# A graph layer whose blocks end with their own quad: beta is added in place, and GpSimd makes one more low part

## The chip, the cores and the metric

The kernel runs on the eight cores of one Trainium2 chip, in one launch. The cores exchange nothing: each computes 512 of the 4096 output rows. The metric is the device time in microseconds of the slowest core, so lower is better. Engines are named as in the profile: PE is TensorE's matmul and PEld its weight load, DVE is VectorE, ACT is ScalarE, POOL is GpSimd, and SP issues transfers.

## The reference, cut to what matters

```python
h = relu(layernorm(x))                                   # x is 4096 x 128
inv_deg = 1 / (sum(adj, axis=1) + beta)                  # adj is 4096 x 4096 float32
agg = adj @ h + beta[:, None] * h
x = x + inv_deg[:, None] * agg @ kernel + bias           # first layer
h = relu(layernorm(x))
messages = h @ W_msg + b_msg
gates = sigmoid((messages @ W_q) @ (messages @ W_k).T / sqrt(128) + gate_bias)
aggregated = (gates * adj * adj) @ messages              # second layer
out = relu(concat([h, aggregated], 1) @ W_upd + b_upd)
x = x + layernorm(out) * gamma + beta_ln
```

The second layer of any row needs the messages of all 4096 nodes, so each core computes the first layer for all rows, and the second for its own 512.

## The kernel before, in words

The first layer runs in eight **blocks** of 512 nodes (`W`). A block's work is `adj_t[b]`, 4096 x 512 in float32 (8 MB), in eight **quads** of 512 neighbours, and each quad in two **pairs** of 256; a pair (`k` from 0 to 15, `adj_unit`) is 128 partitions x 1024 values. For every pair TensorE adds to the block's sums in PSUM (`agg_ps`). A *native* pair is multiplied as float32, two products (L450). A *split* pair has been divided into a rounded high part (`tile_hi`, ScalarE, L678) and the remainder, the low part (`tile_lo`, GpSimd L1094 or VectorE L903), and takes six faster products (L433, L434, L437; the third of each three reads the low part). Pairs 14 and 15 are native in every block, all are in block 0, and more in blocks 1 and 2. The table `LO_ON_VECTOR_GATED` says which low parts VectorE makes in blocks 2 to 7, here 3, 7 and 11; GpSimd makes the others.

The adjacency lies in a ring of ten pairs (`RING`). SP may overwrite a place when its low part is made (or its native product done) and its degrees are added (`place_free`). Split pairs have five places for high and low parts (`TILE_RING`).

VectorE sums the degrees, pair by pair, in PSUM (L889, and L886 for the first two pairs), and folds them at the block's end (L896). The term `beta * h` comes in by four 128x128 products with a diagonal matrix of beta (L468, `add_diagonal`), ahead of a block's pairs; ScalarE writes that matrix at pair 8 of the block before (L686). `beta` is added to the degrees in the epilogue (L908).

Each block's **epilogue** runs inside the next two blocks, cut into steps that are hung behind certain pairs by the tables of constants (`ACT_SUMS = 3`, `PE_TURN = 9`, `POOL_RSTD = 8` and so on): ScalarE copies the sums (L697), TensorE projects them (L482, L484), VectorE makes the residual and its statistics (L921, L864, L868), GpSimd the inverse deviation (L1075, L1066), ScalarE the relu (L711), TensorE turns the result (L491) and makes messages (L496), and ScalarE writes the block's messages over its `h` in `msg`. In blocks 2 to 7 the second layer runs in the stream as well: logits (L433 to L437 on `logit_ps`), sigmoid (L757), gates (L955) and `gate_agg_ps` (L541). Each engine works strictly in the order of its own queue.

On core `c` block 0 is the core's own 512 nodes, and the host lays nodes, quads and blocks out in the order c, c+1, ... So block `b`'s own nodes are its quad `b`, pairs `2b` and `2b+1`.

## Time and profile before

| | before |
|---|---|
| median of 3 runs | 309.63 us (309.01 to 310.36) |
| profiled execution | 307.56 us, span 305.7 us on its slowest core |
| spans of the eight cores | 301.8 to 305.7 us |
| PE busy | 288.3 us (94%), 1183 matmuls |
| DVE busy | 259.2 us (85%), 375 instructions |
| POOL busy | 228.9 us (75%), 149 instructions |
| ACT busy | 189.6 us (62%), 293 instructions |
| L468, products with the diagonal | 8.5 us busy, x64 (8 groups) |
| L1094, low parts on GpSimd | 179.2 us, x69 |
| L903, low parts on VectorE | 39.3 us, x20 |

Times count from the start of the span of the slowest core (core 1). One float32 matmul of the program appears as two records, so the four products with a diagonal are x8. The ends of matmuls are modelled and overlap; their starts tell their pace. "Idle before" is the idle time of the engine just before an instruction, with what ended it.

### The profile page before, as it was taken

Reading aid. Unit: us, or ns where it says so; the run is one execution under the profiler, and the core shown is the slowest. Engines: PE = TensorE matmul, PEld = TensorE weight load, DVE = VectorE, ACT = ScalarE, POOL = GpSimd, SP = SyncE. Lnnn points to the kernel's source line nnn. Section 1 sums busy time; section 2 is a strip of 40 time slices with the busy share of each in tenths; the row PEclk is TensorE's granted clock in tenths of the full one; section 3 lists DMA queues with packets and bytes.
Section 4 is the critical chain, followed back from the end, with each engine's and each line's share of the span. In section 5 each row is a group of like instructions: output and inputs, shape, how many; then the busy total and the mean of one; then the engine's idle time right before and its main releaser. Section 6 shows DMA issues by size and latency. Waiting matters only on the chain.

```text
span 305.7 us, 3868 instructions; the slowest of 8 cores (301.8 to 305.7 us)
## 1 busy us (share of the span) xinstructions
PE 288.3 (94%) x1183; PEld 199.2 (65%) x1183; DVE 259.2 (85%) x375; ACT 189.6 (62%) x293; POOL 228.9 (75%) x149
## 2 busy tenths in 40 slices
PE   7689799979999999999999999999999999999991
PEld 7343355646877658766887668765887678866541
DVE  3478977999999995999999997999899989994734
ACT  4555614566576646867499736784597746943740
POOL 3466893999995667978889969979899969950302
PEclk9999799999999999999999999999999999999997
DMA  6999999998689879999799969999899989940001
GB/s 130 328 369 279 343 330 341 317 339 280 225 271 284 272 185 244 193 366 301 184 323 289 346 219 226 285 369 323 250 176 357 340 270 233 311 202 0 0 0 34
DMA packets 18165, 77.46 MB, mean 253 GB/s; under 512 B 2145, under 2 KB 2401, under 8 KB 14946
## 3 DMA queue, kind: packets, MB, share of 16 engines
q1 hardware_dynamic: 16560, 71.97, 74.9%
q10 hardware_dynamic: 1586, 5.26, 7.3%
q8 instruction: 9, 0.15, 0.2%
q14 instruction: 10, 0.08, 0.1%
HBM read 76.96 MB, written 0.26 MB: 253 GB/s over the span
## 4 chain that ended last, share of the span: by engine, by line
PE 60%; DMA 21%; DVE 6%; POOL 4%; ACT 3%; SPq 3%; issue 2%; POOLq 0%; DVEq 0%; ACTq 0%
DMA adj<-in_adj_t 21%; PE agg_ps L450 10%; PE agg_ps L437 9%; PE agg_ps L433 9%; PE agg_ps L434 9%; PE gate_agg_ps L541 8%; POOL tile_lo L1094 3%; DVE deg_ps L889 2%; PE scr L496 2%; PE scr L484 2%; PE logit_ps L433 2%; PE logit_ps L437 2%; PE logit_ps L434 2%; PE agg_ps L468 1%; SPq L390 1%
## 5 line engine op out<-in xcount | busy, mean ns | idle before, releaser
L1094 POOL TENSOR_TENSOR tile_lo<-adj,tile_hi 128x1024 fp32r<-128x1024 f32 x69 | 179.2, 2621 | 30.4 <-ACT tile_hi L678 30.4
L889 DVE TENSOR_TENSOR deg_ps<-deg_ps,adj 128x1024 f32<-128x1024 f32 x112 | 137.4, 1227 | 10.0 <-DMA adj<-in_adj_t 3.0
L678 ACT ACTIVATE tile_hi<-adj 128x1024 fp32r<-128x1024 f32 x89 | 92.8, 1055 | 39.9 <-DMA adj<-in_adj_t 20.5
L433 PE MATMUL agg_ps<-tile_hi,h_hi 128*128 128x512 f32 x178 | 74.9, 421 | 0.0
L450 PE MATMUL agg_ps<-adj,msg 128*128 128x512 f32 x148 | 68.6, 604 | 5.2 <-DMA adj<-in_adj_t 5.2
L437 PE MATMUL agg_ps<-tile_lo,h_hi 128*128 128x512 f32 x178 | 70.0, 393 | 1.6 <-DVE tile_lo L903 1.6
L434 PE MATMUL agg_ps<-tile_hi,h_lo 128*128 128x512 f32 x178 | 69.4, 390 | 0.0
L450 PEld LDWEIGHTS agg_ps<-adj,msg 128*128 128x128 f32 x148 | 27.8, 194 | 36.3 <-issue 28.4
L903 DVE TENSOR_TENSOR tile_lo<-adj,tile_hi 128x1024 fp32r<-128x1024 f32 x20 | 39.3, 1966 | 0.8 <-ACT tile_hi L678 0.8
L437 PEld LDWEIGHTS agg_ps<-tile_lo,h_hi 128*128 128x128 f32 x178 | 33.4, 188 | 10.1 <-DVE tile_lo L903 2.1
L434 PEld LDWEIGHTS agg_ps<-tile_hi,h_lo 128*128 128x128 f32 x178 | 33.5, 188 | 8.6 <-issue 2.4
L433 PEld LDWEIGHTS agg_ps<-tile_hi,h_hi 128*128 128x128 f32 x178 | 33.5, 188 | 8.3 <-issue 2.2
L541 PE MATMUL gate_agg_ps<-gate_adj,msg 128*128 128x512 f32 x48 | 22.6, 592 | 0.0
L664 ACT ACTIVATE msg<-x,agg_sb 128x128 f32<-128x128 f32 x32 | 13.2, 484 | 14.7 <-POOL agg_sb L1066 14.7
L1058 POOL TENSOR_SCALAR ve_sb<-mean_var_sb 128x2 f32<-128x2 f32 x4 | 1.1, 273 | 26.0 <-DVE mean_var_sb L868 25.9
L757 ACT ACTIVATE logit_ps<-logit_ps,rows_sb 128x1024 f32<-128x1024 f32 x14 | 15.0, 1073 | 5.9 <-PE logit_ps L437 5.9
L697 ACT ACTIVATE agg_sb<-agg_ps 128x512 f32<-128x512 f32 x7 | 4.2, 599 | 21.7 <-PE agg_ps L450 21.7
L541 PEld LDWEIGHTS gate_agg_ps<-gate_adj,msg 128*128 128x128 f32 x48 | 9.1, 190 | 11.5 <-issue 11.2
L864 DVE BATCH_NORM_STATS2 agg_sb<-x 128x6 f32<-128x128 f32 x32 | 6.9, 279 | 10.6 <-DMA x<-in_x 10.6
L886 DVE TENSOR_TENSOR deg_ps<-adj 128x1024 f32<-128x1024 f32 x7 | 15.1, 2159 | 0.9
L955 DVE TENSOR_TENSOR gate_adj<-gate_adj,logit_ps 128x1024 f32<-128x1024 f32 x12 | 14.5, 1210 | 0.0
L750 ACT ACTIVATE gate_adj<-gate_adj 128x1024 f32<-128x1024 f32 x12 | 12.6, 1046 | 0.0
(127 smaller groups left out, 340.4 us busy)
## 6 DMA issues: line engine op xcount, KB each, us to landing
adj<-in_adj_t SPq DMA_DIRECT2D x80, 512.0 KB, 12.3
adj<-in_adj_t SPq DMA_DIRECT2D x25, 1024.0 KB, 10.7
gate_adj<-in_adj_t ACTq DMA_DIRECT2D x10, 512.0 KB, 10.1
x<-in_x SPq DMA_DIRECT2D x3, 512.0 KB, 13.9
gate_adj<-in_adj_t SPq DMA_DIRECT2D x2, 512.0 KB, 8.1
x<-in_x SPq DMA_DIRECT2D x2, 256.0 KB, 3.9
w_sb<-in_weights SPq DMA_DIRECT2D x1, 384.0 KB, 15.3
out<-node_a SPq DMA_DIRECT2D x2, 128.0 KB, 1.7
```

Of the source, the lines that this page charges most:

```text
L433: pe.matmul(dst, w_hi, m_hi, start=start, stop=False)
L434: pe.matmul(dst, w_lo, m_hi, start=False, stop=False)
L437: return pe.matmul(dst, w_hi, m_lo, start=False, stop=stop)
L450: mm = pe.matmul(dst, msg[:, c, :], adj_unit(b, k)[:, i, :], start=start, stop=stop)
L541: mm = pe.matmul(gate_agg_ps[:, :], msg[:, c, :], gate_pair(x, pr)[:, i, :], start=c == 0, stop=c == CHUNKS - 1)
L678: act.activation(tile_hi[:, tile_slot(unit), :, :], adj_unit(b, k), ACT.Copy).then_inc(hi_ready, 1)
L757: act.activation(logits_of(m)[:, :, :], logits_of(m)[:, :, :], ACT.Sigmoid, bias=GATE_BIAS, scale=float(F) ** -0.5).then_inc(sig_ready, 1)
L886: dve.tensor_tensor(deg_ps[:, :, :], adj_unit(b, 0), here, ALU.add).then_inc(deg_added, 1)
L889: dve.tensor_tensor(deg_ps[:, :, :], deg_ps[:, :, :], here, ALU.add).then_inc(deg_added, 1)
L903: dve.tensor_tensor(tile_lo[:, s, :, :], adj_unit(b, k), tile_hi[:, s, :, :].bitcast(F32), ALU.subtract).then_inc(lo_vector_ready, 1)
L955: dve.tensor_tensor(gate_pair(x, pr), gate_pair(x, pr), logits_of(m)[:, :, :], ALU.mult).then_inc(gate_ready, 1)
L1094: pool.tensor_tensor(tile_lo[:, s, :, :], adj_unit(b, k), tile_hi[:, s, :, :].bitcast(F32), ALU.subtract).then_inc(lo_pool_ready, 1)
```

## The change

Blocks 2 to 7 take their quads in a turned order, so that a block's own quad comes last, on the native pairs 14 and 15 (`own_place`, `source_quad`); blocks 0 and 1 keep their order, and in block 1 the own pairs 2 and 3 are native already. The products with the diagonal go from blocks 1 to 7. Instead VectorE adds the diagonal to the own quad where it lies in the ring: per own pair one add over 2 x 128 of the 1024 values (`add_diagonal` of VectorE), two pairs ahead of that pair's degrees, one ahead in block 1. TensorE, and the pair's degrees, wait for it. Since beta is then in the degrees too, `inverse_degrees` adds it for block 0 alone. ScalarE writes a block's diagonal at pair 1 of the block itself (block 1's still at pair 8 of block 0). And low part 11 of the blocks 2 to 7 is made by GpSimd.

```diff
-LO_ON_VECTOR_GATED = (3, 7, 11)
+LO_ON_VECTOR_GATED = (3, 7)
+DIAGONAL_AHEAD = {1: 1}
...
-ACT_DIAGONAL = 8
+ACT_FIRST_DIAGONAL, ACT_DIAGONAL = 8, 1
...
+def own_place(b):
+    return b if b < GATED_FROM else QUADS - 1
+
+def source_quad(b, q):
+    return (q + b - own_place(b)) % QUADS
+
+def chunk_at(b, k, i):
+    return source_quad(b, k // 2) * QUAD + k % 2 * PAIR + i
...
+        def own_pair(b, k):
+            return b > 0 and k // 2 == own_place(b)
...
-                        load_unit(b, 2 * q + pr, adj_t[b, q][:, pr * PAIR:(pr + 1) * PAIR, :])
+                        load_unit(b, 2 * q + pr, adj_t[b, source_quad(b, q)][:, pr * PAIR:(pr + 1) * PAIR, :])
...
-                    c = k * PAIR + i
+                    c = chunk_at(b, k, i)
...
                             adj_ready(pe, b, k)
+                            if own_pair(b, k):
+                                pe.wait_ge(diagonal_added, diagonals_added(b, k))
...
-                    if k == 0:
-                        add_diagonal(b)
+                    if k == 0 and b == 0:
+                        first_diagonal()
+                    if k == 0 and b >= 2:
+                        pe.wait_ge(msg_ready, b - 1)
...
-                    if k == ACT_DIAGONAL and b < LAST:
-                        set_diagonal(b + 1)
+                    if b == 0 and k == ACT_FIRST_DIAGONAL:
+                        set_diagonal(1)
+                    if b > 1 and k == ACT_DIAGONAL:
+                        set_diagonal(b)
...
+            def add_diagonal(b, k):
+
+                adj_ready(dve, b, k)
+                dve.wait_ge(diagonal_ready, b + 1)
+                half = k % 2
+                own = adj_unit(b, k).rearrange("p i w -> p (i w)")
+                here = bass.AP(tensor=own.tensor, offset=own.offset + half * PAIR * P,
+                               ap=[own.ap[0], [W + P, PAIR], [1, P]])
+                dve.tensor_tensor(here, here, diagonal[:, half * PAIR:(half + 1) * PAIR, :],
+                                  ALU.add).then_inc(diagonal_added, 1)
...
+                    ahead = DIAGONAL_AHEAD.get(b, 2)
+                    if own_pair(b, k + ahead):
+                        add_diagonal(b, k + ahead)
```

VectorE in the middle of a gated block (6), from the degrees of pair 7 to those of pair 15, before:

```order
L903 TENSOR_TENSOR tile_lo<-adj,tile_hi 128x1024
L889 TENSOR_TENSOR deg_ps<-deg_ps,adj 128x1024 x4
L955 TENSOR_TENSOR gate_adj<-gate_adj,logit_ps 128x1024
L903 TENSOR_TENSOR tile_lo<-adj,tile_hi 128x1024
L889 TENSOR_TENSOR deg_ps<-deg_ps,adj 128x1024 x4
L955 TENSOR_TENSOR gate_adj<-gate_adj,logit_ps 128x1024
```

The same place now (L947 is the low part, L933 the degrees, L1000 the gate product, L914 the new add):

```order
L947 TENSOR_TENSOR tile_lo<-adj,tile_hi 128x1024
L933 TENSOR_TENSOR deg_ps<-deg_ps,adj 128x1024 x4
L1000 TENSOR_TENSOR gate_adj<-gate_adj,logit_ps 128x1024
L933 TENSOR_TENSOR deg_ps<-deg_ps,adj 128x1024
L914 TENSOR_TENSOR adj<-adj,diagonal 128x2x128
L933 TENSOR_TENSOR deg_ps<-deg_ps,adj 128x1024
L914 TENSOR_TENSOR adj<-adj,diagonal 128x2x128
L933 TENSOR_TENSOR deg_ps<-deg_ps,adj 128x1024 x2
L1000 TENSOR_TENSOR gate_adj<-gate_adj,logit_ps 128x1024
```

The second low part of this stretch (pair 11) is gone, and the adds to pairs 14 and 15 stand ahead of the degrees of pairs 12 and 13.

GpSimd between the normalisers of two gated blocks, before and, below it, now:

```order
L1066 TENSOR_TENSOR ve_sb<-ve_sb 128x4
L1094 TENSOR_TENSOR tile_lo<-adj,tile_hi 128x1024 x11
L1075 TENSOR_TENSOR ve_sb<-ve_sb,minus_half 128x4
```

```order
L1114 TENSOR_TENSOR ve_sb<-ve_sb 128x4
L1142 TENSOR_TENSOR tile_lo<-adj,tile_hi 128x1024 x12
L1123 TENSOR_TENSOR ve_sb<-ve_sb,minus_half 128x4
```

One more low part stands in each round of GpSimd, between those of pairs 10 and 12.

## Rows read from the trace of the kernel before

**Rows 1.** The page: TensorE's busy time, and the chain by engine.

```profile
PE 288.3 (94%) x1183; PEld 199.2 (65%) x1183; DVE 259.2 (85%) x375; ACT 189.6 (62%) x293; POOL 228.9 (75%) x149
PE 60%; DMA 21%; DVE 6%; POOL 4%; ACT 3%; SPq 3%; issue 2%; POOLq 0%; DVEq 0%; ACTq 0%
```

**Rows 2.** Windows by block, from 2: length, busy us, clock, DMA share, GB/s.

```profile
77.29:110.54 33.25, 33.25 (x140) 23.59 (x139) 32.25 (x39) 21.34 (x31) 26.35 (x12) 1.00 0.83 256
110.54:146.12 35.58, 35.17 (x152) 25.51 (x151) 31.46 (x37) 23.79 (x33) 28.78 (x13) 1.00 0.96 268
...
213.64:246.83 33.19, 33.19 (x148) 24.82 (x147) 31.17 (x37) 23.97 (x33) 30.08 (x13) 1.00 0.94 281
246.83:280.00 33.17, 33.17 (x149) 24.78 (x147) 28.11 (x36) 22.58 (x29) 22.11 (x10) 1.00 0.70 212
sum 202.71, PE 201.79 PEld 148.11 DVE 186.62 ACT 139.24 POOL 166.94; mean PE 33.63 PEld 24.69 DVE 31.10 ACT 23.21 POOL 27.82
```

**Rows 3.** The chain that ended last, in order: start, us, what; block 6.

```profile
213.60 0.89 PE agg_ps L468 x8
...
230.36 0.28 PE agg_ps L437
```

**Rows 4.** Timeline of GpSimd, block 6: start, us, instruction [idle before <-releaser].

```profile
209.94 3.34 POOL L1094 TENSOR_TENSOR tile_lo<-adj,tile_hi 128x1024 fp32r<-128x1024 f32 x1
215.52 7.08 POOL L1094 TENSOR_TENSOR tile_lo<-adj,tile_hi 128x1024 fp32r<-128x1024 f32 x3 [2.24 <-ACT tile_hi L678]
222.99 3.44 POOL L1094 TENSOR_TENSOR tile_lo<-adj,tile_hi 128x1024 fp32r<-128x1024 f32 x1 [0.38 <-ACT tile_hi L678]
226.39 1.00 POOL L1075 TENSOR_TENSOR ve_sb<-ve_sb,minus_half 128x4 f32<-128x4 f32 x1
227.53 0.20 POOL L1066 TENSOR_TENSOR ve_sb<-ve_sb 128x4 f32<-128x4 f32 x1
227.69 18.44 POOL L1094 TENSOR_TENSOR tile_lo<-adj,tile_hi 128x1024 fp32r<-128x1024 f32 x7
```

**Rows 5.** Timeline of VectorE, block 6.

```profile
219.05 0.16 DVE L908 TENSOR_TENSOR inv_deg<-agg_ps,cols_sb 128x4 f32<-128x4 f32 x1 [0.88 <-PE scr L484]
...
222.94 1.21 DVE L903 TENSOR_TENSOR tile_lo<-adj,tile_hi 128x1024 fp32r<-128x1024 f32 x1
...
230.35 3.20 DVE L903 TENSOR_TENSOR tile_lo<-adj,tile_hi 128x1024 fp32r<-128x1024 f32 x1
...
242.35 1.56 DVE L886 TENSOR_TENSOR deg_ps<-adj 128x1024 f32<-128x1024 f32 x1
```

**Rows 6.** Timeline of ScalarE, block 6.

```profile
213.64 0.60 ACT L697 ACTIVATE agg_sb<-agg_ps 128x512 f32<-128x512 f32 x1 [3.61 <-PE agg_ps L450]
...
222.81 1.27 ACT L686 ACTIVATE diagonal<-ident,cols_sb 128x128 f32<-128x128 f32 x4
```

**Rows 7.** The view of tile `tile_lo`: count, ns min/median/max, first and last start.

```profile
L1094 POOL TENSOR_TENSOR tile_lo<-adj,tile_hi x69: 2352/2402/3439, 50.7 to 269.0; 128x1024 fp32r<-128x1024 f32 x69
```

**Rows 8.** Groups by line and form: count | busy us, mean ns | idle before.

```profile
L1017 DVE TENSOR_TENSOR msgt_lo<-node_b,msgt_hi 128x256 fp32r<-128x256 f32 x2 | 0.9, 426 | 1.3 <-ACT node_b L837 1.3
```

**Rows 9.** Waits of SP's queue: us in total, times, longest.

```profile
SPq L384 <- DVE deg_ps L889: 57.5, 43, 3.5
```

**Rows 10.** Timeline of VectorE, block 1.

```profile
42.81 2.05 DVE L886 TENSOR_TENSOR deg_ps<-adj 128x1024 f32<-128x1024 f32 x1
46.28 2.57 DVE L889 TENSOR_TENSOR deg_ps<-deg_ps,adj 128x1024 f32<-128x1024 f32 x2 [1.42 <-DMA adj<-in_adj_t]
...
51.59 2.54 DVE L903 TENSOR_TENSOR tile_lo<-adj,tile_hi 128x1024 fp32r<-128x1024 f32 x1 [0.81 <-ACT tile_hi L678]
```

**Rows 11.** Timeline of TensorE, block 1.

```profile
66.01 0.50 PE L437 MATMUL agg_ps<-tile_lo,h_hi 128*128 128x512 f32 x1 [1.65 <-DVE tile_lo L903]
```

**Rows 12.** Timeline of ScalarE, end of block 3.

```profile
131.04 1.06 ACT L678 ACTIVATE tile_hi<-adj 128x1024 fp32r<-128x1024 f32 x1 [0.68 <-DMA adj<-in_adj_t]
...
137.36 1.06 ACT L678 ACTIVATE tile_hi<-adj 128x1024 fp32r<-128x1024 f32 x1 [1.90 <-DMA adj<-in_adj_t]
```

More of the change, by code:

```diff
@@ L33 @@
 LN_EPS = 1e-5
-NATIVE = {b: (14, 15) for b in range(BLOCKS)}
+NATIVE = {}
 NATIVE[0] = tuple(range(UNITS))
@@ L40 @@
 NATIVE[2] = (4, 8, 12, 14, 15)
-LO_ON_VECTOR_GATED = (3, 7, 11)
+for _b in range(3, BLOCKS):
+    NATIVE[_b] = (14, 15)
+LO_ON_VECTOR_GATED = (3, 7)
 LO_ON_VECTOR = (5, 10)
+DIAGONAL_AHEAD = {1: 1}
 GROUPS = QUADS
@@ L216, in gnn_kernel @@
         diagonal_used = sem("diagonal_used")
+        diagonal_added = sem("diagonal_added")
         degrees_summed = sem("degrees_summed")
@@ L289, in gnn_kernel, with diagonals_added @@
                 landed_count[b, k] = ring_place, 16 * arrivals[ring_place]
+        def own_pair(b, k):
+            return b > 0 and k // 2 == own_place(b)
+        def diagonals_added(b, k):
+            return PAIR * (b - 1) + k % 2 + 1
         def adj_unit(b, k):
@@ L411, in _ @@
                     if d:
-                        load_quad(b, q, adj_t[b, q])
+                        load_quad(b, q, adj_t[b, source_quad(b, q)])
                 else:
                     for pr in range(2):
-                        load_unit(b, 2 * q + pr, adj_t[b, q][:, pr * PAIR:(pr + 1) * PAIR, :])
+                        load_unit(b, 2 * q + pr, adj_t[b, source_quad(b, q)][:, pr * PAIR:(pr + 1) * PAIR, :])
                 if d in X_LOAD_AFTER_QUAD:
@@ L443, in neighbour_sums @@
                 for i in range(PAIR):
-                    c = k * PAIR + i
-                    start, stop = False, c == CHUNKS - 1
+                    c = chunk_at(b, k, i)
+                    start, stop = b > 0 and k == 0 and i == 0, k == UNITS - 1 and i == PAIR - 1
                     if native(b, k):
@@ L459, in neighbour_sums, with first_diagonal @@
                 mm.then_inc(native_used if native(b, k) else split_used, 1)
-            def add_diagonal(b):
-                if b >= 2:
-                    pe.wait_ge(msg_ready, b - 1)
-                pe.wait_ge(diagonal_ready, b + 1)
-                pe.wait_ge(h_ready, group_of(b * QUAD) + 1)
+            def first_diagonal():
+                pe.wait_ge(diagonal_ready, 1)
+                pe.wait_ge(h_ready, 1)
                 for a in range(QUAD):
-                    mm = pe.matmul(sub(agg_ps[:, b % 2, :], a), msg[:, b * QUAD + a, :], diagonal[:, a, :], start=a == 0,
-                                   stop=False)
+                    mm = pe.matmul(sub(agg_ps[:, 0, :], a), msg[:, a, :], diagonal[:, a, :], start=a == 0, stop=False)
                 mm.then_inc(diagonal_used, 1)
@@ L680, in set_diagonal @@
             def set_diagonal(b):
-                if b:
-                    act.wait_ge(diagonal_used, b)
+                if b == 1:
+                    act.wait_ge(diagonal_used, 1)
+                if b > 1:
+                    act.wait_ge(diagonal_added, PAIR * (b - 1))
                 for a in range(QUAD):
@@ L733, in message_out @@
                     act.wait_ge(h_lo_ready, GROUPS)
-                act.wait_ge(native_used, max(n for n, (b, k) in enumerate(NATIVES) if k // 2 == e) + 1)
+                act.wait_ge(native_used, max(n for n, (b, k) in enumerate(NATIVES) if source_quad(b, k // 2) == e) + 1)
                 act.activation(nodes(msg, e), by_chunk(agg_ps[:, e % 2, :]), ACT.Copy).then_inc(msg_ready, 1)
@@ L881, in add_degrees @@
                 adj_ready(dve, b, k)
+                if own_pair(b, k):
+                    dve.wait_ge(diagonal_added, diagonals_added(b, k))
                 here = adj_unit(b, k)
@@ L906, in inverse_degrees @@
             def inverse_degrees(e, sums):
-                dve.tensor_tensor(inv_deg[:, :], sums, cols_sb[:, e * QUAD:(e + 1) * QUAD],
-                                  ALU.add).then_inc(degrees_summed, 1)
-                dve.wait_ge(degrees_summed, e + 1)
-                dve.reciprocal(inv_deg[:, :], inv_deg[:, :]).then_inc(inv_ready, 1)
+                if e == 0:
+                    dve.tensor_tensor(inv_deg[:, :], sums, cols_sb[:, 0:QUAD], ALU.add).then_inc(degrees_summed, 1)
+                    dve.wait_ge(degrees_summed, 1)
+                    sums = inv_deg[:, :]
+                dve.reciprocal(inv_deg[:, :], sums).then_inc(inv_ready, 1)
                 dve.wait_ge(inv_ready, e + 1)
```

## The prediction

> **What bounds the kernel now.** I read the page first: TensorE is busy 94% of the span, and the chain of waits runs 60% through it and 21% through arriving adjacency [rows 1]. An average over stages says little, so next comes the busy time in windows from one copy of a block's sums to the next, the six windows being blocks 2 to 7, of which four stand here with their sum [rows 2]. From block 2 on TensorE has no idle time worth naming: 201.79 of 202.71 us. A plain block (6 or 7) takes 33.2 us. GpSimd works 30.08 us in block 6 and VectorE 31.17 us. So there are three engines within 10% of each other, and the question for anything taken off TensorE is which of the other two is next.
>
> The answer lies in how the three meet, so I read block 6 engine by engine. GpSimd [rows 4]: after the low part of pair 2 (209.94 + 3.34 = 213.28) it is idle 2.24 us, until ScalarE has rounded pair 4. ScalarE could not, since it stands at the copy of block 5's sums, which waits 3.61 us for block 5's end [rows 6]. Then GpSimd makes parts 4, 5, 6 (7.08 us for three), is idle 0.38 us, makes part 8 (3.44), two small steps of the normaliser (226.39 to 227.73), and then seven parts without a break, 18.44 us: 9, 10, 12, 13 and the next block's 0, 1, 2. TensorE's product of low part 9 starts at 230.36 and is on the chain at 0.28 us where 0.23 is usual [rows 3]: part 9 ended at about 230.1 and TensorE met it with nothing to spare. So GpSimd has 2.24 + 0.38 us of idle time in a block, but its run from pair 4 to part 9 starts at the end of the block before and ends just when TensorE wants it.
>
> The second fact is that GpSimd and VectorE exclude each other. A low part of GpSimd takes 2.40 us as a rule (median in the tile's view, minimum 2.35) and up to 3.44 [rows 7]. Part 8 is such a long one: VectorE made its low part 7 from 222.94 in 1.21 us [rows 5], and part 8, begun at 222.99, took 1.04 us more than the median. The other way round, VectorE's part 11 began at 230.35 and took 3.20 us: it waited for part 10 of GpSimd to end, and part 12 was then late by about 1.0. The add that opens a block's degrees (both operands in SBUF) behaves so as well, 1.56 us at 242.35; the degree adds that read PSUM don't (two in 2.57 us beside work of GpSimd [rows 10]). Part 3 on VectorE fell into GpSimd's idle 2.24 us and delayed nothing.
> The Trainium skill, "SBUF — State Buffer", section "Who interferes with whom", has this as a rule: a VectorE instruction with two SBUF inputs and a GpSimd instruction that reads SBUF take the same port pair, and the first holds it for the whole instruction. By this page the added adds belong to the class that waits, as each has both operands in SBUF.
>
> **The change, part by part.**
> *Taken from TensorE:* seven groups of four products with the diagonal, one ahead of each of the blocks 1 to 7. A group is 0.89 us [rows 3]. Seven make 6.2 us; that is the most that the change can give.
> *Block 1* gives none of it: TensorE there waits 1.65 us for low part 10 of VectorE [rows 10, 11], so what it gains earlier it waits longer. What is added ahead of that on VectorE: add 2, put ahead of the opening degree add (42.81), has to wait for the quad whose degrees start at 46.28, so the opening add goes from 42.81 to some 46.7. It, the second add and the degrees of pairs 2 to 4 then end about 1 us after 51.59, but part 5, which began there, took 2.54 us, since it waited for GpSimd till about 53.05. The delay fits in that wait. Zero, up to +1 if it doesn't.
> *Added on VectorE:* fourteen adds of 128x256 with both operands in SBUF. The nearest row is a subtraction of that size and kind, 0.426 us [rows 8]. Each also waits for the part that GpSimd has in hand, 0 to 2.35 us, and holds GpSimd by 0.27 us (1.04 us of hold for 1024 columns, a quarter of it for 256). One op of 0.16 us an epilogue goes.
> *Moved from VectorE to GpSimd:* part 11 in six blocks. VectorE loses 3.20 us a block, of which 2.0 was waiting. GpSimd gets 2.35 us more.
> *ScalarE's diagonal* (1.27 us, between the rounding of pairs 8 and 9) [rows 6] moves to pair 1 of the same block, ahead of the 3.61 us wait. Nothing there is late, and the rounding of 9 was not what GpSimd waited for: zero. The order of the quads costs and gives nothing: the same bytes in the same pieces.
> *Its wait for its own last pairs:* VectorE adds beta to pair 14 ahead of the degrees of pair 12. Behind it in VectorE's queue stand the degrees of 12 to 15 and the gate product of pair 14; SP's requests wait for degrees too (57.5 us in all [rows 9]). In block 6 this pair is there in time (VectorE now comes 3 us earlier, and then waits at most about 1). In block 3 transfers are late: ScalarE waited at 131.04 for pair 12 and at 137.36 for pair 0 of block 4 [rows 12], so pairs 14 and 15 came in between, about 1.3 us apart, and VectorE stands still until 133 or so instead of 131.
>
> *Now GpSimd's cycle, which decides.* Block 6 before: 30.08 busy + 0.14 of gap inside the normaliser = 30.2. After: + 2.35 (part 11) + 2 x 0.27 (adds) - 1.0 (part 11 no longer holds GpSimd from VectorE) + 1.0 (part 3 no longer meets an idle GpSimd, as its 2.6 us of idle time is used up) = 33.1 us. TensorE's block is now 33.19 - 0.89 = 32.3. So GpSimd is the longer of the two, by 0.8, and the block stays at about 33.2. The same from the side of part 9: parts 11, 13, 0, 1, 2, two opening holds and part 3 end about 0.8 us after the point at which part 4 could start (the copy, then 1.06 of rounding), so part 9 comes 0.8 us later against a TensorE that comes 0.9 earlier and had no slack. The bounds: 32.1 (part 3 still finds a gap; TensorE's 32.3 then rules, gain 0.9) and 34.0 (below, VectorE); I take 33.2, since it is worked out from the rows of the same block.
>
> *Sum.* Block 1: 0. Block 2: GpSimd works 26.35 us there, so the 0.89 is kept: -0.9. Block 3: it has 6.8 us of GpSimd's time free, so -0.9, but + 0.4 for VectorE held by the late pairs. Blocks 4 to 7: 0 each, + 0.4 in block 4 for VectorE entering it late. Behind block 7 nothing changes but the 0.16 us. Together -1.0 us: 306.6 against the profiled execution's 307.56 (span 305.7 + 1.86 around it). The three runs shown have a median 2.07 above that execution; I carry that over: 309.63 - 1.0 = 308.6.
> The Trainium skill, "Perfetto Trace Analysis", section "Optimizing Scalar/DVE Operations", speaks against the move: since the two engines share a read port, moving work between them may not help. Here the trace prices that: part 11 holds the pair for 2.35 us on GpSimd and for about 1.0 on VectorE.
>
> **The rivals.**
> *A, TensorE stays the bound.* The holds would fall in gaps, or parts would end earlier as VectorE makes one fewer. For it: GpSimd's idle 2.6 us is a little more than the 2.35 added, and with part 3 in a gap the cycle is 32.1. Against: the added adds alone use up what is left, and part 9 had no slack. Then blocks 2 to 7 keep 6 x 0.89 = 5.3, or 4.5 with block 3's late pairs: 309.63 - 4.9 = 304.7.
> *B, VectorE becomes the bound, on the slower side.* Place: the five instructions of a block that must catch GpSimd between two parts (opening add, parts 3 and 7, two adds), now that GpSimd has no idle time. VectorE's work without these waits: 33.2 of cycle - 0.88 idle [rows 5] - about 2.9 of waiting (2.0 at part 11, 0.4 each at the opening add and part 3) - 1.21 (part 11 itself) - 0.16 + 0.86 (two adds) = 28.9. It decides from a mean wait of (33.2 - 28.9)/5 = 0.9 us on. A random arrival waits half of 2.35, 1.18: 28.9 + 5.9 = 34.8. Part of this is already hidden, as a late VectorE pushes GpSimd into gaps as well; with half of the 1.6 excess, + 0.8 in blocks 4 to 7 is + 3.2, block 3 gives nothing, block 2 its 0.9: + 2.3, so 311.9. For it: degrees that come later delay the requests for data, in a kernel whose transfers are busy 94% in that block [rows 2]. Against: VectorE is freed of a 3.20 us instruction, the largest in the block.
> *C, the change does not do what it says:* the own pair is added late and TensorE waits at pair 14. VectorE adds it some 6 us ahead of TensorE's turn at 241.5, so this is unlikely; it would look like B.
>
> **How the numbers follow.** Forecast 0.50, A 0.20, B 0.25, C and the rest 0.05. A measurement tells 0.5% (1.55 us) from no change. The forecast's own spread is 306.6 to 310.2: a third of it lies below 308.1 (0.17), the rest within 0.5%. So faster 0.17 + 0.20 = 0.37; slower: B but for a small part, and most of C, 0.25; the same 0.38. For 8 in 10 the range takes in most of both rivals: 305.0 to 312.4.
>
> **What would show it.** Right: GpSimd busy over 32 us in blocks 5 and 6, with no idle piece over 0.5 us; TensorE with idle time of 0.5 to 1 us a block, ended by a low part of GpSimd; blocks 4 to 7 at 33.2 us; the copy of sums at the end of block 3 1.3 to 1.8 us earlier than before, and no further gain after it. Blocks 4 to 7 at 32.3 us with GpSimd idle at pair 4 would show A. Blocks at or over 33.6, VectorE's adds well over 1 us each and the wait of low part 7 on TensorE would show B. A gain in block 1 would refute my reading of part 10 there.

## The result: 1.2% slower, and the profile of the changed kernel

The changed kernel takes 313.3 us (median of 17 runs), the kernel before 309.36 us (17 runs on the same chip). The ratio is 1.0115, 95% interval 1.0087 to 1.0143. Forecast was 308.6 us, and the range, 305.0 to 312.4, did not reach the result. The cores of one die sometimes run at a lower granted clock, which makes an execution some per cent longer, and a ratio compares only executions without this (within 1.5% of the kernel's fastest), which leaves out 3 of the 17 of the changed kernel here and 4 of 12 of the one-add kernel in experiment 5.

The page of after (the profiled execution took 310.11 us, its span 307.8 us, core 7), busy times and then the chain of waits by engine, the two lines that answer to [rows 1]:

```profile
PE 285.9 (93%) x1127; PEld 194.9 (63%) x1127; DVE 259.1 (84%) x376; ACT 190.3 (62%) x293; POOL 236.7 (77%) x155
DVE 29%; DMA 26%; PE 21%; issue 13%; POOL 5%; SPq 3%; ACT 2%; DVEq 0%; POOLq 0%; ACTq 0%
```

TensorE had 60% of the chain before and has 21% now. VectorE went from 6% to 29% with the same busy time. The 56 products are gone (1183 to 1127).

The cores differ much more than before (301.8 to 305.7 us then). Spans of after:

```profile
core 0: 306.4 us, clock 0.986
core 1: 302.0 us, clock 0.985
core 2: 300.0 us, clock 0.986
core 3: 307.2 us, clock 0.990
core 4: 301.9 us, clock 0.997
core 5: 305.0 us, clock 0.988
core 6: 304.9 us, clock 0.996
core 7: 307.8 us, clock 0.982
```

So one core is 1.8 us faster than any core before, and two are over 1 us slower than the slowest. Windows by block show where they part, with the columns of [rows 2]. Core 2, blocks 4, 5 and 6:

```profile
142.57:175.44 32.87, 32.81 (x139) 23.85 (x138) 30.60 (x37) 23.65 (x33) 32.73 (x15) 1.00 0.92 285
175.44:208.33 32.89, 32.82 (x139) 23.86 (x138) 30.64 (x37) 23.63 (x33) 32.74 (x15) 1.00 0.95 288
208.33:241.45 33.12, 32.85 (x139) 23.86 (x138) 30.86 (x37) 23.92 (x34) 32.76 (x15) 1.00 0.92 288
```

The same blocks on core 7:

```profile
143.67:179.12 35.45, 33.00 (x139) 23.88 (x138) 34.47 (x39) 24.18 (x34) 31.13 (x14) 1.00 0.95 277
179.12:212.99 33.87, 32.71 (x139) 23.96 (x138) 32.94 (x38) 23.82 (x34) 31.45 (x14) 1.00 0.94 287
212.99:249.35 36.36, 34.15 (x139) 24.99 (x138) 30.10 (x36) 24.18 (x33) 30.62 (x14) 0.95 0.92 253
```

On core 2 GpSimd (the fifth busy time) works 32.73 of 32.87 us: it is the bound, and the block is 0.3 us shorter than the 33.2 of before. On core 7 GpSimd has idle time again, VectorE (the third) fills 34.47 of 35.45 us of block 4, and block 6 takes 36.36 us with neither of the two full. Block 6 has a cause of its own. Timelines of core 7 (start, us, engine, instruction, idle before), first VectorE, then ScalarE and TensorE:

```profile
235.90 0.43 DVE L914 TENSOR_TENSOR adj<-adj,diagonal 128x256 f32<-128x256 f32 x1 [5.09 <-DMA adj<-in_adj_t]
```

```profile
226.71 1.06 ACT L705 ACTIVATE tile_hi<-adj 128x1024 fp32r<-128x1024 f32 x1 [1.39 <-DMA adj<-in_adj_t]
229.57 1.06 ACT L705 ACTIVATE tile_hi<-adj 128x1024 fp32r<-128x1024 f32 x1 [1.80 <-DMA adj<-in_adj_t]
```

```profile
232.22 1.12 PE L516 MATMUL agg_ps<-ident,node_a 128*128 128x128 f32 x4 [1.97 <-ACT node_a L740]
```

VectorE stood still 5.09 us ahead of the add to pair 14, since that pair had not arrived, and the degrees of pairs 12 to 15 stood behind it in its queue. Yet TensorE waited for nothing of VectorE in this block. But for 0.24 us for GpSimd, what it waited for was ScalarE's relu (L740), 1.97 us: that stood in ScalarE's queue behind two roundings (L705) that had waited 1.39 and 1.80 us for their pairs. After this idle time the granted clock was 0.50 (the 1.2 GHz level) from 232.2 to 234.6 us and 1.00 again from 236, and the products of the block took 34.15 us where the neighbouring blocks have 32.7 to 33.0. So of the 3.2 us over 33.2 some 2.0 are the wait for the relu and some 1.3 the slower clock. The transfers show why the pairs were late, in a window of 216 to 250 us on that core, GB/s in 40 slices:

```profile
GB/s 140 130 116 135 145 145 130 164 173 241 212 361 400 415 414 410 236 140 145 145 193 202 357 414 424 414 299 299 337 294 188 270 333 371 429 410 390 251 207 202
```

The same queue moves 400 GB/s or more in some slices and 116 to 145 in others, with 2 to 9 requests for pairs outstanding throughout. In block 4 of core 7 something else stands out. The waits of core 7 in blocks 4 to 7 (us in total, times, longest):

```profile
ACT tile_hi L705 <- DMA adj<-in_adj_t: 7.9, 5, 1.8
...
DVE adj L914 <- DMA adj<-in_adj_t: 6.7, 2, 5.1
...
PE logit_ps L459 <- DVE gate_adj L1000: 2.8, 2, 1.6
```

The last is a wait that the trace of before does not have on any core: TensorE, about to start the second logits of the block, waits for VectorE's first gate product (L1000), which reads the PSUM tile that the logits overwrite. In TensorE's timeline of block 4, core 7:

```profile
163.80 0.47 PE L459 MATMUL logit_ps<-q_hi,msgt_hi 128*128 128x512 f32 x1 [1.61 <-DVE gate_adj L1000]
```

In the trace of before the gate product of block 6 on core 1 ended at 230.43 (229.22 + 1.21) and the logits began at 231.53: 1.1 us to spare.

```profile
229.22 1.21 DVE L955 TENSOR_TENSOR gate_adj<-gate_adj,logit_ps 128x1024 f32<-128x1024 f32 x1
231.53 0.48 PE L433 MATMUL logit_ps<-q_hi,msgt_hi 128*128 128x512 f32 x1
```

### The profile page after: what moved, and what is told of

The parts are those of the page before. It is cut to its first block, busy times and chain, and to the rows that moved or that the text cites. A ratio compares the mean times of both kernels' runs of the same rounds, so it can differ in the third digit from the quotient of the medians.

```text
span 307.8 us, 3776 instructions; the slowest of 8 cores (300.0 to 307.8 us)
## 1 busy us (share of the span) xinstructions
PE 285.9 (93%) x1127; PEld 194.9 (63%) x1127; DVE 259.1 (84%) x376; ACT 190.3 (62%) x293; POOL 236.7 (77%) x155
## 4 chain that ended last, share of the span: by engine, by line
DVE 29%; DMA 26%; PE 21%; issue 13%; POOL 5%; SPq 3%; ACT 2%; DVEq 0%; POOLq 0%; ACTq 0%
DMA adj<-in_adj_t 19%; DVE deg_ps L933 19%; DMA x<-in_x 7%; PE gate_agg_ps L566 6%; POOL tile_lo L1142 4%; PE agg_ps L478 3%; DVE deg_ps L930 3%; PE agg_ps L463 2%; PE agg_ps L459 2%; PE agg_ps L460 2%; DVE deg_sb L940 2%; SPq L416 1%; DVE stats_sb L895 1%; DVE x L966 1%; DVE gate_adj L1000 1%
## 5 line engine op out<-in xcount | busy, mean ns | idle before, releaser
L1142 POOL TENSOR_TENSOR tile_lo<-adj,tile_hi 128x1024 fp32r<-128x1024 f32 x75 | 186.9, 2524 | 25.4 <-ACT tile_hi L705 25.4
L933 DVE TENSOR_TENSOR deg_ps<-deg_ps,adj 128x1024 f32<-128x1024 f32 x112 | 137.3, 1226 | 6.5 <-DMA adj<-in_adj_t 0.5
L705 ACT ACTIVATE tile_hi<-adj 128x1024 fp32r<-128x1024 f32 x89 | 92.9, 1054 | 42.6 <-DMA adj<-in_adj_t 23.3
L459 PE MATMUL agg_ps<-tile_hi,h_hi 128*128 128x512 f32 x178 | 76.8, 432 | 0.0
L463 PEld LDWEIGHTS agg_ps<-tile_lo,h_hi 128*128 128x128 f32 x178 | 33.4, 188 | 12.3 <-DVE tile_lo L947 3.4
L914 DVE TENSOR_TENSOR adj<-adj,diagonal 128x256 f32<-128x256 f32 x14 | 19.2, 1374 | 13.0 <-DMA adj<-in_adj_t 13.0
L947 DVE TENSOR_TENSOR tile_lo<-adj,tile_hi 128x1024 fp32r<-128x1024 f32 x14 | 24.5, 1749 | 0.0
L459 PE MATMUL logit_ps<-q_hi,msgt_hi 128*128 128x512 f32 x28 | 12.5, 446 | 2.8 <-DVE gate_adj L1000 2.8
L1000 DVE TENSOR_TENSOR gate_adj<-gate_adj,logit_ps 128x1024 f32<-128x1024 f32 x12 | 14.5, 1210 | 0.0
```

The lines of the kernel that those rows point to most:

```text
L459: pe.matmul(dst, w_hi, m_hi, start=start, stop=False)
L463: return pe.matmul(dst, w_hi, m_lo, start=False, stop=stop)
L705: act.activation(tile_hi[:, tile_slot(unit), :, :], adj_unit(b, k), ACT.Copy).then_inc(hi_ready, 1)
L914: dve.tensor_tensor(here, here, diagonal[:, half * PAIR:(half + 1) * PAIR, :], ALU.add).then_inc(diagonal_added, 1)
L933: dve.tensor_tensor(deg_ps[:, :, :], deg_ps[:, :, :], here, ALU.add).then_inc(deg_added, 1)
L947: dve.tensor_tensor(tile_lo[:, s, :, :], adj_unit(b, k), tile_hi[:, s, :, :].bitcast(F32), ALU.subtract).then_inc(lo_vector_ready, 1)
```

## The experiments

Each kernel was timed together with the kernel before on the same chip; "ratio" is against that, with its 95% interval. Windows are read as above. "Data waits" are the waits of ScalarE and VectorE for adjacency pairs in blocks 4 to 7.

**1. Where the add stands.** The theory W was that VectorE's wait for the landing of its own pairs costs; L was GpSimd's load.

```diff
-                    ahead = DIAGONAL_AHEAD.get(b, 2)
+                    ahead = DIAGONAL_AHEAD.get(b, 0)
```

> The changed kernel with one edit: in blocks 2 to 7 VectorE adds beta to pairs 14 and 15 right ahead of the degrees of that same pair, not two pairs ahead, so it waits for no data earlier than it did before the change. Theory W (the early wait for the own pair makes VectorE late wherever data are late, and that lag goes through): all of the loss goes and the gains of blocks 2 and 3 stay, 305 to 308 us against about 309.4 for the kernel before; idle time ahead of the add under 3 us in all, where it was 13.0. Theory L (GpSimd has one part more and VectorE five waits for it a block, rival B of the prediction): nothing changes, 312 to 314 us.

Measured 313.03 us, ratio 1.0157 [1.0122, 1.0193]. VectorE's data waits go to nothing on six cores (1.4 and 0.9 us on the other two), and the loss stays. That does not refute W: experiment 7 shows that this kernel is slow in another way, without any late data. Its complement is the kernel before with that wait and nothing else of the change:

```diff
+                    if b >= 2 and k in (12, 13):
+                        adj_ready(dve, b, k + 2)
```

> The kernel before with only a wait added: in blocks 2 to 7 VectorE waits for the landing of pairs 14 and 15 ahead of the degrees of pairs 12 and 13; nothing is computed in addition. Theory W: this wait alone costs, 2 to 5 us slower than before, in blocks where data are late. Theory L: no change, within 1 us of before. Since low part 11 is still on VectorE here, it comes to the wait about 3 us later than in the changed kernel, so W would see less than the whole 3.5 us.

Measured 308.27 us, ratio 0.9992 [0.9967, 1.0017]. This does not price the wait, as it was hardly ever met. In blocks 2 to 7 VectorE waited for data once, 0.3 us (core 7, block 3); with part 11 still on VectorE it comes there some 3 us later.

**2. Who makes part 11.** First the changed kernel with part 11 on VectorE, then the kernel before with part 11 on GpSimd.

```diff
-LO_ON_VECTOR_GATED = (3, 7)
+LO_ON_VECTOR_GATED = (3, 7, 11)
```

> The changed kernel with low part 11 of blocks 2 to 7 given back to VectorE; the adds stay two pairs ahead. Theory W: VectorE comes to pair 12 about 3 us later and so waits less for pair 14, but what it does wait still goes through: between 309 and 313 us. Theory L: GpSimd has its idle time back, blocks at 32.5 to 33 us, 306 to 308 us.

> The kernel before with only low part 11 of blocks 2 to 7 moved to GpSimd (diagonal still on TensorE). Theory W: no wait for data is added, 308 to 311 us, within 0.5% of the kernel before. Theory L: GpSimd's cycle of some 33 us is the bound and every hold counts: slower by 2 to 5 us.

Measured 313.88 us, 1.0169 [1.0137, 1.0200], and 309.59 us, 1.0046 [1.0021, 1.0072]. With part 11 and the adds, VectorE is the bound: block 5 of core 5 lasts 35.13 us, VectorE works 34.20 of it and GpSimd 30.52. In the kernel before, moving part 11 makes GpSimd the bound at 33.4 us a block, 0.2 over before, and this is nearly the cycle that the prediction worked out. So the move of part 11 is the smaller part of the loss, and the adds are likely to be worse without it (1.0169 against 1.0115, measured on two chips, with intervals that just touch).

**3. Without the adds, and with adds that don't meet GpSimd.** The first leaves beta out of blocks 1 to 7. The second takes its second operand from PSUM (the degree sums instead of the diagonal).

```diff
-                    if own_pair(b, k + ahead):
-                        add_diagonal(b, k + ahead)
```

> The changed kernel without VectorE's adds of beta and without the waits for them (beta is left out of blocks 1 to 7); turned order, moved diagonal writes and part 11 on GpSimd stay. The wait for data is refuted by the first four runs, so now theory V: VectorE has become the bound, since in each block it must catch GpSimd between two parts for each instruction with two SBUF operands, and the two adds are two catches more (mean 1.37 us for work of 0.43). V expects blocks of 32.4 to 33.4 us and 304 to 307 us in all. Theory D (something else of the change costs: the order of the quads, the diagonal written at pair 1, TensorE's wait): 311 to 314 us still.

```diff
-                dve.tensor_tensor(here, here, diagonal[:, half * PAIR:(half + 1) * PAIR, :],
+                dve.tensor_tensor(here, here, deg_ps[:, half, 0:PAIR * P].rearrange("p (i w) -> p i w", i=PAIR),
```

> The changed kernel with the same fourteen adds at the same places, but their second operand read from PSUM (the running degrees) instead of the diagonal in SBUF; the added values are therefore wrong ones. The number of instructions, their waits for data and all waits for them stay; only the collision with GpSimd goes. V expects the add at about 0.45 us instead of 1.37 and 305 to 308 us. D, and any theory in which the number of instructions or the dependency counts, expects 311 to 314.

Measured 308.23 us, 0.9997 [0.9955, 1.0039], and 311.82 us, 1.0132 [1.0081, 1.0184]. The loss comes with the adds. The add itself, on the page of after and of the kernel that reads PSUM (line, xcount | busy us, mean ns | idle before):

```profile
L914 DVE TENSOR_TENSOR adj<-adj,diagonal 128x256 f32<-128x256 f32 x14 | 19.2, 1374 | 13.0 <-DMA adj<-in_adj_t 13.0
```

```profile
L918 DVE TENSOR_TENSOR adj<-adj,deg_ps 128x256 f32<-128x256 f32 x14 | 5.9, 421 | 14.1 <-DMA adj<-in_adj_t 13.0
```

With both operands in SBUF an add takes 1.37 us in the mean, 0.95 of it waiting for GpSimd; with one in PSUM it takes 0.42 and never more than 0.43. By the Trainium skill, "SBUF — State Buffer", section "Who interferes with whom", a VectorE instruction with two SBUF inputs contends with a GpSimd instruction that reads SBUF, and one with at most one SBUF input does not. The trace agrees: 1.37 us against 0.42. Taking the collision away saved 13 us of VectorE's time in the program. What that is worth to the kernel its ratio does not tell. In blocks 4 to 7 this kernel takes 133.4 us a core in the mean (slowest 135.9) where the changed one takes 135.1 (138.5), with the same VectorE data waits (3.8 us a core): some 1.7 us, from one execution of each. But block 2 takes 33.7 us on six cores where the changed kernel has 31.7 to 32.0, with a wait of 1.7 us for the gate product in it. This kernel has a wait that the changed one has not (the add now waits for VectorE's degree step ahead of it); whether that makes block 2 longer was not shown.

**4. Fewer adds, or adds on GpSimd.** One add of 4x128 a block ahead of the degrees of pair 13; then that add on GpSimd and part 11 back on VectorE.

```diff
-                    if own_pair(b, k + ahead):
+                    if b == 1 and own_pair(b, k + ahead):
                         add_diagonal(b, k + ahead)
+                    if b > 1 and k == 13:
+                        add_both(b)
```

> The changed kernel with one add a block (blocks 2 to 7) for both own pairs, 4 x 128 columns, ahead of the degrees of pair 13, instead of two of 2 x 128. One catch a block less. V expects part of the loss back: 308 to 311 us, the add at 1.0 to 2.5 us. D expects no change, 312 to 314.

> The changed kernel with the adds of blocks 2 to 7 made by GpSimd, one a block over both own pairs, ahead of its low part 13, and low part 11 back on VectorE. GpSimd cannot collide with itself. V: VectorE is back at its load of before and GpSimd at 30.2 + 1.3 = 31.5 us, so TensorE's 32.3 rules in most blocks: 304 to 307 us, faster than both kernels. Theory L (GpSimd's load is what counts): 308 to 311.

Measured 311.31 us, 1.0108 [1.0054, 1.0163], and 312.42 us, 1.0127 [1.0077, 1.0177]. The second has blocks of 34.27 us on most cores and TensorE's wait for the first gate product again, 3.5 us in three waits. What all kernels so far that lost over 1% share is this wait. Summed over TensorE's rows and averaged over the cores it is 0 us before, 2.4 in the changed kernel, 3.6 in experiment 1, 4.5 with part 11 on VectorE, and 0.15 without the adds.

**5. The gate product one pair earlier.** One number moves VectorE's first gate product from behind the degrees of pair 10 to behind those of pair 9: in the changed kernel, in the two of experiment 4 (with the add on GpSimd, and with one add), and in the kernel before as the control.

```diff
-DVE_GATE = (10, 14)
+DVE_GATE = (9, 14)
```

> The changed kernel with one number changed: VectorE makes the first gate product of a block behind the degrees of pair 9 instead of pair 10, some 1.3 us earlier in its queue. Theory G (where a block is long, TensorE stands at its second logits, which wait for this gate product: up to 2 us a block; VectorE comes to it late after its catches and the earlier block): these waits shrink from 1.4 to 1.9 us to under 0.5, time 309 to 311.5, some 2 us off the changed kernel. Theory S (the block is bound by the sum of VectorE's work and catches, and the gate is only where it shows): the wait moves to low part 7 or to the relu, time stays at 312 to 313.5.

> The kernel with the add on GpSimd and part 11 on VectorE, with the same earlier gate product. Its blocks of 34.3 us showed one wait of 1.4 us for the gate product and 0.5 us for low part 9. G: blocks of 32.9 to 33.2 us, 307 to 309 in all, level with the kernel before or under it. S: 311 to 313.

> The kernel with one add a block on VectorE, with the same earlier gate product. G: 308 to 310. S: 310.5 to 312.

> The kernel before with only the earlier gate product. TensorE never waited for it there (it is ready about 1.2 us ahead of the second logits): both theories expect no change, within 1 us of the kernel before.

Measured: changed kernel 308.38 us, 1.0010 [0.9983, 1.0037]; add on GpSimd 309.43 us, 1.0026 [0.9998, 1.0054]; one add 308.38 us, 0.9964 [0.9933, 0.9996]; control 307.80 us, 0.9993 [0.9971, 1.0015]. The number gives back 3.2 us of the loss where the change was made and nothing where it wasn't. The one-add kernel is not ahead of before either: over all twelve of its runs the median is 308.38 us against 308.39. With the add on GpSimd the wait for the gate product went, but the gain is in block 2 (33.0 to 31.8 us): blocks 4 to 7 took 136.3 us where they had taken 136.4, since TensorE now waits there for VectorE's low part 7 (0.9 us a block) and for GpSimd (0.5).

The trace of the changed kernel shows what calls this wait up. In 14 of the 32 blocks 3 to 6 of its eight cores VectorE waited 0.8 us or more for data. Behind 13 of them comes a block in which TensorE waits for the gate product, 0.3 to 2.0 us and mostly 1.2; the one without it follows block 6 of core 7, where TensorE itself was late. Behind the other 18 blocks it comes twice, both times after a block that had it already. The pair of lines on core 4, from blocks 5 and 6:

```profile
196.09 1.36 DVE L914 TENSOR_TENSOR adj<-adj,diagonal 128x256 f32<-128x256 f32 x1 [2.17 <-DMA adj<-in_adj_t]
```

```profile
228.27 0.47 PE L459 MATMUL logit_ps<-q_hi,msgt_hi 128*128 128x512 f32 x1 [1.17 <-DVE gate_adj L1000]
```

With the gate product one pair earlier there are 12 such blocks, and the wait comes behind 6 of them, at 0.2 to 0.7 us. Yet the changed kernel with this number is level with before, though four of its cores end at 299.4 to 300.4 us, ahead of any core of before:

```profile
core 0: 304.4 us, clock 0.984
core 1: 299.4 us, clock 0.994
core 2: 300.2 us, clock 0.987
core 3: 304.7 us, clock 0.985
core 4: 299.8 us, clock 0.993
core 5: 306.1 us, clock 0.989
core 6: 300.4 us, clock 0.987
core 7: 305.8 us, clock 0.984
```

**6. Data that can't be late.** Four kernels fetch half of each pair from block 3 on, with all the instructions of the engines kept: before, changed, changed with the earlier gate product, and that with one add.

```diff
+                if b >= 2:
+                    sp.dma_start(adj[:, here, 0:1, :], source[:, 0:1, :]).then_inc(adj_landed[here], 16)
+                    return
                 sp.dma_start(adj[:, here, :, :], source).then_inc(adj_landed[here], 16)
```

> The kernel before, but from block 3 on only the first half of each pair (512 of 1024 columns) is fetched; the other half keeps what an earlier block left there, so the sums aren't the reference's, while every engine does the same work. Both theories: the waits of ScalarE and VectorE for adjacency pairs in blocks 4 to 7 go to about 0, blocks 4 to 7 stay at 33.2 us on every core (TensorE has no idle time in them) and the block 3 falls from 35 to about 33.5. Time 303 to 307 us. It is the base for the three others.

> The changed kernel with the same halved data. If the late first gate product is the cause of the loss (theory V, VectorE late), blocks 4 to 7 still show 34 us on some cores and the time stays over that of before with halved data by 0.3 to 1%. If the loss is late data alone (theory D taken to its end), blocks 4 to 7 are 32.8 us on all cores and the time is 0.5 to 1% below that of before with halved data.

> The changed kernel with the first gate product right after the degrees of pair 9 and halved data. By D: blocks 4 to 7 at 32.8 us on all eight cores, spans within 1 us of each other, time 2 to 3 us (0.7 to 1%) below before with halved data. By V: 33.2 to 34 us on some cores still, ended by the relu or the gate product, and a time within 0.3% of before with halved data.

> One add of 4x128 a block, the first gate product right after the degrees of pair 9, and halved data. By D: as the kernel with two adds or better by 0 to 0.5 us, so 0.8 to 1.2% below before with halved data. By V: within 0.3% of it.

Measured: before 307.33 us (0.9956 [0.9927, 0.9984] against before with all data), changed 304.92 us (0.9887 [0.9827, 0.9947]), with the earlier gate product 304.91 us (0.9884 [0.983, 0.9938]), with one add 304.88 us (0.987 [0.9803, 0.9936]). By the medians the changed kernel is 2.4 us, 0.8%, faster than before, and the gate product's place is worth nothing. The windows of blocks 4 to 6, before with halved data and below it changed with halved data, both core 4:

```profile
146.81:179.99 33.18, 33.18 (x148) 24.82 (x147) 30.79 (x37) 23.55 (x33) 30.09 (x13) 1.00 0.69 160
179.99:213.17 33.18, 33.18 (x148) 24.82 (x147) 30.82 (x37) 23.55 (x33) 30.10 (x13) 1.00 0.69 159
213.17:246.41 33.24, 33.24 (x148) 24.83 (x147) 30.89 (x37) 23.67 (x34) 30.09 (x13) 1.00 0.70 159
```

```profile
144.40:177.29 32.89, 32.83 (x139) 23.85 (x138) 30.61 (x37) 23.66 (x33) 32.75 (x15) 1.00 0.67 160
177.29:210.18 32.89, 32.82 (x139) 23.85 (x138) 30.62 (x37) 23.66 (x34) 32.75 (x15) 1.00 0.63 160
210.18:243.34 33.16, 32.89 (x139) 23.86 (x138) 30.62 (x37) 23.86 (x34) 32.78 (x15) 1.00 0.70 159
```

Blocks 4 to 7 together take 131.9 us on all eight cores of the changed kernel, and 132.9 to 133.0 on all eight of before. With all data the changed kernel's cores range from 131.8 to 138.5 us there, and those of before from 132.9 to 134.0. So the loss needs full transfers. Halving them takes both the late arrivals and the load on memory away; that lateness is at work is what the 13 of 14 blocks of experiment 5 show, and that the load on memory does nothing besides is not shown.

**7. The late add with halved data, and the one add one pair later.** The first is the kernel of experiment 1 with the halved fetch. The second has all data, the earlier gate product, and its one add ahead of the degrees of pair 14.

> The changed kernel with each add right ahead of the degrees of its own pair, and from block 3 on only the first half of each pair fetched (so the sums aren't the reference's). If only late data puts VectorE out of step: blocks 4 to 7 of 32.9 us on all cores and the time of the changed kernel with halved data, 304.9 us, within 0.3%. If the place alone makes VectorE late: blocks of 34 to 35 us on most cores, TensorE waiting over 1 us for the first gate product, and 308 to 313 us.

> Full data. One add of 4x128 a block, now ahead of the degrees of pair 14 instead of pair 13, and the first gate product after the degrees of pair 9. If VectorE's waits for the own quad are what still costs on the slowest core, they shrink (from 2.4 to 6.4 us a core in four blocks to under 3) and the time is 0.4 to 0.8% below before. If the add's place behind the late gate products matters more, TensorE waits for pair 14 and the time is level with before or up to 0.5% over it.

Measured 311.76 us, 1.0118 [1.0095, 1.0142], and 307.86 us, 0.9995 [0.9971, 1.0019]. The first settles a point that I had expected otherwise: with the add at its own pair VectorE is late by itself, without any late data. Its blocks 5 and 6 (core 5):

```profile
179.44:214.32 34.88, 33.08 (x139) 23.88 (x138) 33.70 (x37) 23.86 (x34) 31.76 (x14) 1.00 0.51 151
214.32:249.21 34.89, 33.08 (x139) 23.88 (x138) 33.35 (x37) 23.97 (x34) 31.51 (x14) 1.00 0.53 151
```

So the same instructions, with the two adds in another place of VectorE's queue, settle at 34.9 us a block in place of 32.9. VectorE's timeline of block 6 tells them apart: the two low parts, the adds and the opening add. In the changed kernel with halved data (core 4):

```profile
207.98 1.58 DVE L950 TENSOR_TENSOR tile_lo<-adj,tile_hi 128x1024 fp32r<-128x1024 f32 x1
...
214.72 0.18 DVE L959 RECIPROCAL inv_deg<-agg_ps 128x4 f32<-128x4 f32 x1 [1.34 <-PE scr L512]
...
218.42 1.82 DVE L950 TENSOR_TENSOR tile_lo<-adj,tile_hi 128x1024 fp32r<-128x1024 f32 x1
...
227.94 0.90 DVE L917 TENSOR_TENSOR adj<-adj,diagonal 128x256 f32<-128x256 f32 x1 [0.28 <-DMA adj<-in_adj_t]
...
229.90 1.50 DVE L917 TENSOR_TENSOR adj<-adj,diagonal 128x256 f32<-128x256 f32 x1
...
237.56 1.87 DVE L933 TENSOR_TENSOR deg_ps<-adj 128x1024 f32<-128x1024 f32 x1
```

And with the add at its own pair (core 5):

```profile
215.87 1.21 DVE L950 TENSOR_TENSOR tile_lo<-adj,tile_hi 128x1024 fp32r<-128x1024 f32 x1
...
224.49 3.00 DVE L950 TENSOR_TENSOR tile_lo<-adj,tile_hi 128x1024 fp32r<-128x1024 f32 x1
...
237.49 0.90 DVE L917 TENSOR_TENSOR adj<-adj,diagonal 128x256 f32<-128x256 f32 x1
...
240.75 2.50 DVE L917 TENSOR_TENSOR adj<-adj,diagonal 128x256 f32<-128x256 f32 x1
...
246.33 2.71 DVE L933 TENSOR_TENSOR deg_ps<-adj 128x1024 f32<-128x1024 f32 x1
```

Over their unhindered times (1.21 a low part, 0.42 an add, 1.22 the opening add) the five take 0.37 + 0.61 + 0.48 + 1.08 + 0.65 = 3.2 us more in the first, 0.64 each, and VectorE still has 1.34 us of idle time. In the second they take 0 + 1.79 + 0.48 + 2.08 + 1.49 = 5.8 us more, 1.17 each. VectorE has no such idle time there, GpSimd idles instead, and TensorE waits for the gate product once a block:

```profile
216.19 10.21 POOL L1145 TENSOR_TENSOR tile_lo<-adj,tile_hi 128x1024 fp32r<-128x1024 f32 x4 [3.13 <-ACT tile_hi L708]
```

```profile
PE logit_ps L462 <- DVE gate_adj L1003: 4.7, 4, 1.2
```

ScalarE waits there for the late add as well, 5.8 us in three waits, before it writes the next diagonal. It still waits 10.2 us in four for the end of a block's sums, so nothing shows that this holds the block. The earlier gate product was not tried with the add at its own pair.

## Why the prediction was wrong

*The terms of the forecast, where its regime holds.* The gate was GpSimd's cycle, forecast at 33.1 us. Measured 32.89, 32.89, 33.16 and 32.93 us for blocks 4 to 7 with halved data, and the same on core 2 with all data: a miss of 0.2, and in the right place, with GpSimd busy 32.75 us. Blocks 4 to 7 gave 1.0 us where the forecast was 0, + 0.4 in block 4. Block 3 gave 0.7 (34.96 to 34.24) where the forecast was 0.9 - 0.4. Block 2's window is 1.5 us shorter, but about 0.7 of that is where the window starts: the copy that opens it came that much later against TensorE's own products than before. That leaves the 0.89 of the forecast. Block 1 gave no gain that the cores' scatter of some 3 us there lets one see. The sum was forecast at -1.0 and is -2.4 without late data.

*The step that failed* is "In block 6 this pair is there in time (VectorE now comes 3 us earlier, and then waits at most about 1)". It took the arrivals of one core in one execution as those of all. VectorE waited 5.09 us there on core 7, and in blocks 4 to 7 it waited for data on seven of eight cores, 1.7 to 6.9 us a core, where it did not at all on any core of before. The forecast had + 0.4 for this wait in block 3 and as much for its echo in block 4, and nothing for a new wait in blocks 4 to 7. What the runs showed in its place: with the pairs there in time these blocks take 131.9 us, with all data up to 138.5. How the wait turns into longer blocks is the next point.

*The edge that was missed.* The part-by-part working named what was queued behind the add, the degrees and the gate product of pair 14, but not the *first* gate product and TensorE's second logits behind it. This edge had 1.1 us to spare and TensorE came 0.9 us earlier. Moving that gate product by one pair took the ratio from 1.0115 to 1.0010, and did nothing in the kernel before. It costs nothing where data is on time either. So the two act together: VectorE late from data or catches, then TensorE held by the gate product.

*What more there was on the slowest core.* Core 7 took 6.6 us over 131.9 in blocks 4 to 7. TensorE's waits for the gate product and for low part 7 in blocks 4 and 5 make some 3.5 of it. Block 6 makes 3.3, and there the late data reached TensorE through ScalarE: the wait of 1.97 us for the relu, then the slower clock. This edge shows in other kernels too, in the kernel before with a wait of 0.41 us at most, and in the kernel without adds with 2.17 us (core 6, block 4: 36.53 us, mean clock 0.95). The prediction had no term for it.

*GpSimd's cycle* showed the sign that the prediction named: with halved data TensorE's weight loads wait for a low part of GpSimd, 3.7 us in eight waits over the four blocks of core 2. Little of it reaches the products, 0.2 us.

*Rival B* had a chance of 0.25 and was the nearest: it named VectorE's five catches of GpSimd, slower blocks, a point of decision at a mean catch of 0.9 us, and 34.8 us for a block with catches of 1.18. All three of its signs appeared: adds of 1.37 us, TensorE waiting for low part 7 (0.7 us), blocks over 33.6. But catches alone don't do it, as the block is 32.9 us with data in time and catches of 0.64. The block of 34.89 us with catches of 1.17 is that of another program, with the add at its own pair, so its nearness to B's numbers is in part luck. Where B fell short was the size: I took half of the excess in blocks 4 to 7, + 0.8 a block. On the slowest core of after the four blocks took 35.45, 33.87, 36.36 and 32.87 us, + 5.8 us over 4 x 33.2, as data waits came on top, and of that 3.2 in block 6 is the relu and the clock, which are not VectorE's. B was priced for a mean core and the metric is the slowest.

*Rival A* is refuted: no block took 32.3 us. *Rival C*, TensorE waiting at pair 14 for the add, is refuted as well: no wait of TensorE for the add stands in the trace.

*What stays open.* On full data no version is clearly ahead of before: one add a block was 0.9964 [0.9933, 0.9996] in one place and 0.9995 [0.9971, 1.0019] in the next, and the medians over all runs of the first are level. The 0.8% that the products are worth is eaten on the slowest core. The kernel before hid 6.8 us of ScalarE's data waits on a core at 1.0 us of block time (134.0 against 132.9 to 133.0); why the shorter blocks hide less, in the kernel without adds too (135.1 us on its slowest core, at 8.7 us of data waits, where the largest piece is the wait for the relu and the slow clock behind it), was not settled.

## What to carry to other kernels

Work that is taken off the bound and put on an engine with little slack must be followed to every instruction that the bound engine waits for on it, not only those behind the new work: an edge that shows no wait in the old profile can be the first to show when one side comes earlier and the other later. Look for the next edge by its spare time, here 1.1 us. A long wait of another engine explains a slow block only if it ends in a wait of the bound engine: VectorE's 5.09 us did not, and ScalarE's 1.80 us did. And where the slowest of many cores counts, price a new wait for data by the worst stretch of any core and not by the one that the timeline shows; a kernel that fetches half of its data tells quickly whether transfers are involved.

## What the runs showed of the hardware that was not expected

- Two programs that differ only in where two small adds stand settle at 32.9 and 34.9 us a block. That the reason is the phase in which VectorE and GpSimd meet is argued from the five catches (0.64 and 1.17 us), not shown.
- The rate of a core's transfers is far from even with 2 to 9 requests outstanding: 116 to 145 GB/s for some 6 us and over 400 GB/s soon after. In the trace of before one pair landed 9.6 us behind the last (core 6, block 5, where 1.3 us is usual at the full rate), and that block took 34.10 us in place of 33.2.
- An add of 128x256 took 0.42 us with one operand in PSUM, next to GpSimd's low parts, and 1.37 us in the mean with both in SBUF.
- After TensorE had been idle for 1.97 us its granted clock was 0.50 for some 2.4 us, which cost 1.3 us of products (core 7, block 6). A wait of 2.00 us on core 3, ended at 199.27, was followed by no fall: the clock stayed at 1.00. What tells the two apart was not looked into.
